# Attention with q and k turned by VectorE, a one-pass spread and an output product in three f32r passes

### What does this kernel compute?

```python
x = _rmsnorm(tokens, norm_w)
q = x @ Wq
k, v = jnp.split(x @ Wkv, 2, axis=-1)
q, k, v = (split(q), split(k), split(v))     # b, 16 heads, 512, 64
q = _head_rmsnorm(q, q_gamma)
k = _head_rmsnorm(k, k_gamma)
sim = jnp.einsum('bhid,bhjd->bhij', q, k)
sim = jnp.tanh(sim / SOFTCLAMP) * SOFTCLAMP
sim = sim * DIM_HEAD ** (-0.5)
attn = jax.nn.softmax(sim, axis=-1)
out = jnp.einsum('bhij,bhjd->bhid', attn, v)
out = out.transpose(0, 2, 1, 3).reshape(b, n, HEADS * DIM_HEAD)
return out @ Wo
```

### What does the change do?

q, k and v are stored apart. q and k are loaded in pieces of 32 floats, so that 32x32 blocks already lie where they go, and VectorE transposes within the blocks. They are loaded two pairs ahead, and so is v. The turning stands first in VectorE's work of each pair. The PSUM bank that TensorE's turning had is a second bank of `px`. The spread takes its reciprocals as f32r, with the rounded part and the remainder in two rows of one operand, so that one product adds them. The output product takes `o` and `wo` as a rounded part and a remainder each, in three f32r products.

```diff
-                            sp.dma_start(qkv_dram[bass.ds(n, 1), :, t * P:(t + 1) * P, a, :].rearrange("n q p d -> p (n q) d"),
+                            sp.dma_start(qkv_dram[bass.ds(n, 1), :, a, t * P:(t + 1) * P, :].rearrange("n q p d -> p (n q) d"),
...
-        qkv = s.sb("qkv", [P, 4, GT, 3, P])
+        qk = s.sb("qk", [P, 2, 2, SEQ])
+        vs = s.sb("vs", [P, 2, GT, P])
...
-        turned = s.ps("turned", [P, 2, SEQ])
+        flat = s.ps("flat", [P, SEQ])
-        px = s.ps("px", [P, SEQ])
+        px = s.ps("px", [P, 2, SEQ])
...
-        later = [((0, 0), "spread", 2), ((0, 1), "spread", 3), ((1, 1), "sums", 1),
-                 ((2, 0), "spread", 4), ((2, 1), "spread", 5), ((3, 0), "spread", 6), ((3, 1), "spread", 7),
-                 ((4, 0), "out", 0), ((4, 1), "out", 1), ((5, 0), "out", 2), ((5, 1), "out", 3)]
-        own = [((6, 1), "sums", 0), ((7, 0), "spread", 0), ((7, 1), "spread", 1)]
+        later = [((0, 0), "spread", 1), ((0, 1), "spread", 2), ((1, 0), "spread", 3), ((1, 1), "sums", 1),
+                 ((2, 1), "spread", 4), ((3, 0), "spread", 5), ((3, 1), "spread", 6), ((4, 0), "spread", 7),
+                 ((4, 1), "out", 0), ((5, 0), "out", 1), ((5, 1), "out", 2), ((6, 0), "out", 3)]
+        own = [((6, 1), "sums", 0), ((7, 1), "spread", 0)]
...
+                def load_qk(n, p):
+                    for c in range(4):
+                        rows = slice(32 * c, 32 * c + 32)
+                        sp.dma_start(qk[rows, p % 2].rearrange("i a (b j) -> i (a b) j", j=32),
+                                     qkv_dram[bass.ds(n, 1), p, 0:2, :, rows].rearrange("n a (b i) j -> i (n a b) j", i=32)
+                                     ).then_inc(qk_landed[p % 2], 16)
...
-                        if not (isinstance(n, int) and n == BATCH - 1 and p >= PAIRS - 4):
+                        if not (isinstance(n, int) and n == BATCH - 1 and p >= PAIRS - 2):
+                            coming = (n, p + 2) if p < PAIRS - 2 else (n + 1, p + 2 - PAIRS)
+                            wait_at(sp, k_turned, m + 1, ready)
+                            load_qk(*coming)
                             wait_at(sp, pv_ready, m + 3, ready)
-                            load(*((n, p + 4) if p < 4 else (n + 1, p - 4)))
+                            load_v(*coming)
...
                 def turn_pair(n, p):
                     v, m = p % 2, PAIRS * n + p
+                    wait_at(dve, qk_landed[p % 2], 256 * n + (64 * (p // 2) + 64), ready)
...
+                    dve.transpose(flat[:], qk[:, p % 2, 0, :]).then_inc(q_turned, 1)
...
+                    dve.transpose(flat[:], qk[:, p % 2, 1, :]).then_inc(k_turned, 1)
...
                     if what == "sums":
+                        dve.reciprocal(rec[:], px[:, bank, :]).then_inc(rec_made, 1)
...
+                        dve.tensor_copy(rec_both[:], rec[:]).then_inc(rec_rounded, 1)
...
+                        dve.scalar_tensor_tensor(out=rec_both[:], in0=rec_both[:].bitcast(F32), scalar=second[:, 0:1],
+                                                 in1=rec[:], op0=ALU.mult, op1=ALU.add).then_inc(rec_ready, 1)
                     elif what == "spread":
-                        dve.tensor_tensor(o[:, which, :], raw[:, which, :], px[:], ALU.mult).then_inc(px_free, 1)
+                        dve.tensor_tensor(raw[:, which, :], raw[:, which, :], px[:, bank, :], ALU.mult).then_inc(quotient_ready, 1)
...
+                        dve.tensor_copy(o[:, which, :], raw[:, which, :]).then_inc(o_high, 1)
...
+                        dve.tensor_tensor(o_lo[:, which, :], raw[:, which, :], o[:, which, :].bitcast(F32), ALU.subtract
+                                          ).then_inc(o_ready, 1)
...
                 def batch(n):
                     for p in range(PAIRS):
+                        if not last_pair(n, p):
+                            turn_pair(*((n, p + 1) if p + 1 < PAIRS else (n + 1, 0)))
                         if not (isinstance(n, int) and n == 0 and p == 0):
                             keep_raw(*((n, p - 1) if p else (n - 1, PAIRS - 1)))
...
+                dve.tensor_copy(wo[:], wo_raw).then_inc(wo_high, 1)
+                dve.wait_ge(wo_high, 1)
+                dve.tensor_tensor(wo_lo[:], wo_raw, wo[:].bitcast(F32), ALU.subtract).then_inc(wo_ready, 1)
...
-                            last = pe.transpose(turned[:, a, t * P:(t + 1) * P], qkv[:, p % 4, t, a, :], const.ident[:])
...
-                        last = pe.matmul(px[:], spread[:, which % 4].rearrange("p v d -> p (v d)"), rec[:], start=True, stop=True)
+                        last = pe.matmul(px[:, bank, :], spread[:, which % 4].rearrange("p v d -> p (v d)"), rec_both[:], start=True, stop=True)
...
-                            last = pe.matmul(px[:, 0:D], o[:, p, tokens], wo[:, p, :], start=(p == 0), stop=(p == PAIRS - 1))
+                            for k, (x, by) in enumerate(((o, wo), (o, wo_lo), (o_lo, wo))):
+                                last = pe.matmul(px[:, bank, 0:D], x[:, p, tokens], by[:, p, :], start=(p == 0 and k == 0),
+                                                 stop=(p == PAIRS - 1 and k == 2))
```

More of the change, by code:

```diff
@@ L959, in attend @@
         ready = const.ready
-        wo = s.sb("wo", [P, PAIRS, D])
+        wo, wo_lo = s.sb("wo", [P, PAIRS, D], F32R), s.sb("wo_lo", [P, PAIRS, D], F32R)
         gamma = s.sb("gamma", [P, 2, PAIRS])
         scale = s.sb("scale", [P, PAIRS])
-        qkv = s.sb("qkv", [P, 4, GT, 3, P])
+        qk = s.sb("qk", [P, 2, 2, SEQ])
+        vs = s.sb("vs", [P, 2, GT, P])
         qT, qT_lo = s.sb("qT", [P, 2, SEQ], F32R), s.sb("qT_lo", [P, 2, SEQ], F32R)
@@ L968, in attend @@
         raw = s.sb("raw", [P, PAIRS, SEQ])
-        o = s.sb("o", [P, PAIRS, SEQ])
-        rec = s.sb("rec", [P, SEQ])
+        o, o_lo = s.sb("o", [P, PAIRS, SEQ], F32R), s.sb("o_lo", [P, PAIRS, SEQ], F32R)
+        wo_raw = raw[:, 0:PAIRS // 2].rearrange("p a n -> p (a n)").rearrange("p (q d) -> p q d", q=PAIRS)
+        rec, rec_both = s.sb("rec", [P, SEQ]), s.sb("rec_both", [P, SEQ], F32R)
         column = s.sb("column", [P, 2, 32])
-        spread = s.sb("spread", [P, 4, 2, DH])
-        turned = s.ps("turned", [P, 2, SEQ])
+        second = s.sb("second", [P, 1])
+        spread = s.sb("spread", [P, 4, 2, DH], F32R)
         pS = s.ps("pS", [P, 2, 2, SEQ])
+        flat = s.ps("flat", [P, SEQ])
         pO = s.ps("pO", [P, SEQ])
-        px = s.ps("px", [P, SEQ])
-        landed = s.sem("landed")
-        qkv_landed = s.sems("qkv_landed", 4)
+        px = s.ps("px", [P, 2, SEQ])
+        landed, wo_landed = s.sem("landed"), s.sem("wo_landed")
+        qk_landed, v_landed = s.sems("qk_landed", 2), s.sems("v_landed", 2)
         columns_set, spread_set, setup = s.sem("columns_set"), s.sem("spread_set"), s.sem("setup")
@@ L983, in attend @@
         pv_ready, raw_kept, added = s.sem("pv_ready"), s.sem("raw_kept"), s.sem("added")
-        px_psum, px_free, rec_ready = s.sem("px_psum"), s.sem("px_free"), s.sem("rec_ready")
+        px_psum, px_free = s.sem("px_psum"), s.sem("px_free")
+        wo_high, wo_ready = s.sem("wo_high"), s.sem("wo_ready")
+        quotient_ready, o_high, o_ready = s.sem("quotient_ready"), s.sem("o_high"), s.sem("o_ready")
+        rec_made, rec_rounded, rec_ready = s.sem("rec_made"), s.sem("rec_rounded"), s.sem("rec_ready")
         stored = s.sem("stored")
@@ L1000, in use_at @@
                     if isinstance(n, int) and n == 0:
-                        return (what, n, which, k - len(later)) if k >= len(later) else None
-                    return what, (n if k >= len(later) else n - 1), which, USES * n + (k - len(later))
+                        return (what, n, which, k - len(later), (k - len(later)) % 2) if k >= len(later) else None
+                    return what, (n if k >= len(later) else n - 1), which, USES * n + (k - len(later)), (k - len(later)) % 2
             return None
@@ L1006, in epilogue @@
             for k, (place, what, which) in enumerate(later):
-                step(what, BATCH - 1, which, USES * BATCH + (k - len(later)))
+                step(what, BATCH - 1, which, USES * BATCH + (k - len(later)), (k - len(later)) % 2)
         def over_batches(eng, batch):
@@ L1021, in _, with load_v @@
             def _(sp):
[L1022 to L1025, removed]
+                def load_qk(n, p):
[4 more added lines that the diff above has]
+                                     ).then_inc(qk_landed[p % 2], 16)
+                def load_v(n, p):
+                    sp.dma_start(vs[:, p % 2], qkv_dram[bass.ds(n, 1), p, 2].rearrange("n (t p) d -> p (n t) d", p=P)
+                                 ).then_inc(v_landed[p % 2], 16)
                 def store(n):
@@ L1033, in batch @@
                         m = PAIRS * n + p
-                        if not (isinstance(n, int) and n == BATCH - 1 and p >= PAIRS - 4):
+                        if not (isinstance(n, int) and n == BATCH - 1 and p >= PAIRS - 2):
```

(105 more changed lines are left out.)

3 lines of the change are left out of this document (2 added, 1 removed).

### What did one profiled run look like?

The page is one execution under the profiler, slowest core; times in us unless marked ns, Lnnn a source line. Parts: engine busy times, 40 slices in busy tenths (PEclk is TensorE's granted clock), DMA queues, the critical chain, the costliest instruction groups (busy, mean ns, idle before and its releaser), DMA issues. The chain is left out here.

```text
span 2722.4 us, 50377 instructions
## 1 busy us (share of the span) xinstructions
PE 2221.4 (82%) x15500; PEld 1545.4 (57%) x15500; DVE 1470.1 (54%) x2269; ACT 1192.6 (44%) x1396; POOL 1148.1 (42%) x712
## 2 busy tenths in 40 slices
PE   4079994999879999999998508999587953999978
PEld 1079993777634555455544307998364531666646
DVE  4933334776634444443453593333584568666667
ACT  2022223666567666766673102222123433666622
POOL 2034443777757656765663103444001112444400
PEclk9589996999989999999998858999798975999989
DMA  4859944666632222222220456994301100000001
GB/s 154 328 165 300 300 110 129 200 201 188 190 124 82 71 77 69 89 67 76 69 89 8 150 217 192 303 299 85 106 31 56 58 31 23 24 31 31 24 28 46
DMA packets 246786, 328.35 MB, mean 121 GB/s; under 512 B 12577, under 2 KB 213665, under 8 KB 234017
## 3 DMA queue, kind: packets, MB, share of 16 engines
q1 hardware_dynamic: 228256, 301.93, 33.8%
q0 software_dynamic: 18432, 25.18, 4.9%
HBM read 230.60 MB, written 100.66 MB: 122 GB/s over the span
## 5 line engine op out<-in xcount | busy, mean ns | idle before, releaser
L1129 POOL TENSOR_TENSOR attn_total<-attn_total,attn_pr 128x1024 f32<-128x1024 f32 x128 | 303.9, 2374 | 206.1 <-ACT attn_pr L1151 198.0
L1146 ACT ACTIVATE attn_pr<-attn_pS 128x1024 f32<-128x1024 f32 x256 | 248.1, 1021 | 224.9 <-PE attn_pS L1184 224.9
L1151 ACT ACTIVATE attn_pr<-attn_pr 128x2048 f32<-128x2048 f32 x128 | 244.8, 1912 | 9.8
L1196 PE MATMUL attn_pO<-attn_pr,attn_qkv 128*64 128x512 f32 x1024 | 248.0, 605 | 1.3 <-ACT attn_pr L1151 1.3
L869 POOL TENSOR_TENSOR heads_rn<-heads_ss,const_minus_half 128x16 f32<-128x16 f32 x64 | 207.0, 3248 | 78.0 <-DVE heads_ss L825 77.3
L631 PE MATMUL moe_b_pH<-moe_b_xgT,moe_b_w 128*128 128x128 f32 x1536 | 185.7, 280 | 0.0
L631 PE MATMUL moe_a_pH<-moe_a_xgT,moe_a_w 128*128 128x128 f32 x1536 | 185.1, 280 | 0.0
L631 PEld LDWEIGHTS moe_b_pH<-moe_b_xgT,moe_b_w 128*128 128x128 f32 x1536 | 176.9, 194 | 7.9 <-issue 7.9
L631 PEld LDWEIGHTS moe_a_pH<-moe_a_xgT,moe_a_w 128*128 128x128 f32 x1536 | 176.3, 193 | 7.9 <-issue 7.9
L1125 POOL TENSOR_TENSOR attn_total<-attn_pr 128x1024 f32<-128x1024 f32 x64 | 152.3, 2380 | 60.9 <-ACT attn_pr L1151 56.4
L938 PE MATMUL heads_pc<-heads_w,heads_xT 128*128 128x512 f32 x384 | 153.3, 399 | 8.7 <-DVE heads_xT_lo L818 8.7
(11 more groups left out here) (411 smaller groups left out, 4823.0 us busy)
## 6 DMA issues: line engine op xcount, KB each, us to landing
moe_a_w<-in_w SPq DMA_DIRECT2D x48, 1024.0 KB, 6.1
qkv<-heads_qkv SPq DMA_DIRECT2D x96, 512.0 KB, 3.3
attn_qkv<-qkv SPq DMA_DIRECT2D x64, 768.0 KB, 4.4
moe_b_w<-in_w SPq DMA_DIRECT2D x48, 1024.0 KB, 6.1
moe_a_w<-in_w SPq DMA_DIRECT2D x48, 256.0 KB, 8.8
moe_b_w<-in_w SPq DMA_DIRECT2D x48, 256.0 KB, 8.8
all_x<-x SPq DMA_DIRECT2D x16, 512.0 KB, 5.9
gz<-mamba_proj_gz SPq DMA_DIRECT2D x32, 256.0 KB, 2.0
```

The costliest lines, as they stand in the source:

```text
L1129: pool.tensor_tensor(total[:, p], total[:, p], pr[:, b, :, j, :], ALU.add).then_inc(added, 1)
L1146: act.activation(pr[:, p % 2, :, j, :], pS[:, j % 2], ACT.Tanh).then_inc(tanh_ready, 1)
L1151: act.activation(keys, keys, ACT.Exp, scale=CLAMP * DH ** -0.5).then_inc(exp_ready, 1)
L1196: last = pe.matmul(pO[rows, :], qkv[:, p % 4, j, 2, rows], pr[:, p % 2, v, j, :], start=(j == 0), stop=(j == GT - 1))
```

### How fast was the old version?

| | |
|---|---|
| median of 3 runs | 2726.24 us (2724.82 to 2732.91) |
| the profiled execution | 2724.11 us |
| its span | 2722.4 us |
| TensorE busy | 2221.4 us (82%) |
| VectorE busy | 1470.1 us (54%) |
| ScalarE busy | 1192.6 us (44%) |
| GpSimd busy | 1148.1 us (42%) |
| q, k, v load of one pair, issue to landing | 4.4 us |

### Did it help?

Slower: a run takes 5.4% more time than it did.

The changed kernel takes 2873.98 us (median of 4 runs, 2871.47 to 2880.23) against 2725.53 us for the kernel before: a ratio of 1.0544, 95% interval 1.0517 to 1.057, so 148 us slower. The profiled execution took 2874.15 us, its span 2872.4 us.

What follows compares the result with a forecast made beforehand. VectorE was to replace TensorE as the attention stage's bound, at 9.4 us a pair, 9.7 with waiting. 64 x 1.2 = 77 us less, minus some 10 for rounding `wo` and slower first loads, gave 2662 us, range 2600 to 2800.

Steps and rivals of the forecast that it cites:

- TensorE would be relieved of 16.7 us for each batch of eight pairs, to 70: Attention scores: turning 8.3, spread 6.4 and output product about 2 us leave TensorE's 87 us batch, leaving 8.8 a pair.
- VectorE would become the bound at 9.4 us for a pair, with some waiting 9.7: Attention scores: VectorE's work, gaps of 8 us included, sums to 75 us a batch; 64 x 1.2 = 77 us less.
- Its passes would take 0.69 us each: VectorE in attention: transposes and added spread passes each priced at the 0.69 us it pays for 128x512.
- TensorE at full clock: Attention stage: TensorE taken as the bound before the change, 98.59 of 100 us busy at full clock.
- Some 10 us for the rounding of `wo` and slower first loads: Attention stage: a cost of some 10 us, taken off the 77 us gain.
- The rival, loads in packets of 128 bytes: q and k loads: packets cost 55 ns, not 30, pacing pairs at 15 us, about 2990 us; slower overall 0.30.

### Why was the prediction wrong?

**What cost the time.** TensorE and VectorE were tied into a ring of waits, and the stage ran at the length of the ring and not at the sum of its fullest engine. The values of a pair wait for VectorE's copy of the pair before; that copy now stands behind 4.9 us of turning; and the turning stands behind VectorE's last use of the spread or output bank, which TensorE makes only after the values. TensorE's wait before the values rose from 1.3 to 193.5 us, 190.9 of it for that copy, while its busy time over the scores fell only from 690 to 652. VectorE in turn waited 204 us over the scores for TensorE's spreads, output products and sums. With the turning on VectorE alone, its place in the order, its loads and its two banks of `px` kept, the kernel lost 64 us; with the f32r spread and output product and their rounding alone it lost 40; with both 148. A part of the ring was its order: with the copy placed ahead of the turning and all else equal the kernel took 2838 us in place of 2874, and with both rounding passes reading PSUM as well 2806, still 81 us above the kernel before. Whether VectorE's turning could gain in another order, between its two uses of `px` say, was not tried.

**TensorE would be relieved of 16.7 us for each batch of eight pairs, to 70.** Near in its terms, for operations at full clock: the spread fell from 1.1 to about 0.44 us, the output product from 3.7 to about 3.0 (24 steps 0.12 us apart), and the transposes left. Wrong in its sum: eight batches make 134 us, and TensorE's busy time over the scores fell by 38, to 10.2 us for a pair and not 8.8; the values product alone took 54 us more. And relief of an engine shortens a stage only while that engine is what the others wait for, and it was not so any longer.

**VectorE would become the bound at 9.4 us for a pair, with some waiting 9.7.** This is the step that failed. The sum was near: 574 us busy over 64 pairs is 9.0 us, where the forecast had 8.4 before its gaps, and the small gaps between its operations add 0.8. What was missing is the waiting: a pair took 849 / 64 = 13.3 us, 3.6 more than forecast, 230 us over the stage, and VectorE waited 227 us in it, 209 of them for TensorE. I added up each engine and took the larger, and put a blanket 0.3 us on the waits. The diff itself shows the ring: the turning moved ahead of the copy, with the second half's use behind it. The runs showed it in three ways. Work taken from VectorE did not come out in full: rounding passes shortened by 56 us gave nothing, transposes shortened by 64 us gave 35 (VectorE's busy time fell by 47). Moving one operation, with no work taken away, gave 36. And the kernel in which VectorE turns and has no rounding passes lost 64 us with VectorE busy only 406 of 775 us.

**Its passes would take 0.69 us each.** Right for the transposes (0.73), too low for the passes that touch SBUF alone: the rounding of `o` took 0.82 and its remainder 1.44 us in the mean, up to 2.1 and 2.8 while GpSimd was adding. It mattered less than it seems: moved to PSUM the passes took 0.69 each, and the time did not change; only with the copy placed ahead of the turning as well were they worth 31 us.

**TensorE at full clock.** I priced every product at the clock of before. Behind a wait of 5.4 us the values product of a half pair ran at a granted clock of 0.50, 1.2 GHz, and took 3.68 us; right behind other work it ran at 1.00, 2.4 GHz, and took 1.94. Over the stage the values product alone took 302 us in place of 248, at a granted clock of 0.87 in place of 1.00. The Trainium skill, "TensorE: Matmul & The Clock Gate", section "Part 1: The HAM clock gate", says that the array's clock is gated to half or full rate by how busy it was; the trace agrees, with two durations that stand 1.9 to one. This loss follows from the ring: with TensorE turning again the clock was 0.97 and the values took 258 us.

**Some 10 us for the rounding of `wo` and slower first loads.** Not what decided it: the first score began only 2 us later, at 770.9 us and not at 768.9.

**The rival, loads in packets of 128 bytes.** Named as the strongest way to the slower side; the time did go to that side, but not for this. Each of the four loads of a pair landed 3.1 us (median) after its issue, and VectorE waited for them 17 us in the whole stage, in five waits. The DMA share was 0.32 of 849 us, 272 us, and before 0.24 of 697, 167 us. Taking some 15 us off either for the stores, the kernel before spent about 74 ns of a DMA engine on a packet of 1,536 bytes, so v's 512 bytes are put at a third of that, and what is left gives 12 to 13 ns for a packet of 128 bytes, not 30: an estimate from those shares.

What stays open: how the f32r spread and output product alone, with TensorE turning, could be made to pay and not lose 40 us. The trace shows where the loss is: TensorE stood idle 74 us over the scores, not 7, of which 48 before scores for the remainder of the turned k and 19 before values for the copy. VectorE's held-up passes are not the reason, since with both reading PSUM at 0.69 us that kernel took 2767 us in place of 2765: TensorE then waited 24 us for k and 38 for the copy. Whether a gain was hidden by the single bank of `px`, which came free later there (TensorE's wait for it before the spread rose from 8.5 to 25.6 us), was not tried.

### What carries over to other kernels?

When work moves from a full engine to a free one, do not add up the engines: draw the ring. Take the two in-order programs side by side, start at one operation, follow each wait to what it stands behind on the other engine, and add until you are back; where that length is more than the larger sum, as it was here, it is what a pass of the loop costs, and here the engine that was relieved also paid in its clock. Before you shorten an operation, ask whether its engine waits right behind it: 56 us taken from two passes here gave nothing, as most of it went into waits.

### What did the runs show of the hardware?

VectorE's operations with SBUF on all sides were held up while GpSimd ran its additions; those that read PSUM on one side were not. In the kernel where TensorE turns again, VectorE on its timeline:

```profile
1125.17 0.69 DVE L1107 TENSOR_TENSOR attn_raw<-attn_raw,attn_px 128x512 f32<-128x512 f32 x1 [0.27 <-PE attn_px L1256]
1125.99 2.58 DVE L1110 CAST attn_o<-attn_raw 128x512 fp32r<-128x512 f32 x1
1128.69 0.69 DVE L1112 TENSOR_TENSOR attn_o_lo<-attn_raw,attn_o 128x512 fp32r<-128x512 f32 x1
```

and GpSimd in the same stretch:

```profile
1123.40 4.89 POOL L1170 TENSOR_TENSOR attn_total<-attn_total,attn_pr 128x1024 f32<-128x1024 f32 x2 [2.16 <-ACT attn_pr L1192]
```

The multiplication that reads PSUM took its usual 0.69 us under GpSimd's additions; the cast from SBUF to SBUF, 0.43 us when left alone, lasted until they had ended (1128.57 against 1128.29 us), and the next pass took 0.69 again. The Trainium skill, "GPSIMD Engine Reference", section "Specifications", says that GpSimd shares its SBUF interfaces with VectorE, with contention for operations in a two-port mode or with two SBUF inputs; the trace agrees: in the changed kernel the cast from SBUF to SBUF took up to 2.1 us for 0.43, and the pass with two SBUF inputs up to 2.8 for 0.69. The price of the cure is visible too: the cast took 0.43 us from SBUF alone and 0.69 from PSUM. The Trainium skill, "VectorE: DVE Perf Modes", section "Why PSUM operands drop a tier", has f32 from PSUM at the single rate, and the trace agrees with it.

VectorE's transpose of 128x512 f32 into PSUM in 32x32 blocks took 0.73 us, and 0.22 us for 128x32.
